# Two PSUM banks in one VectorE pass: the cosine products of a rotary embedding in a six-layer attention kernel

**Profiler page.** One profiled execution on the slowest core, in us unless ns is written; L12 is line 12 of the kernel. 1 busy time (PEld: TensorE's weight loads), 2 busy tenths in 40 slices (PEclk: granted clock), 3 DMA queues, 4 the chain that ended last, 5 costly groups with the idle time before them and its releaser, 6 DMA issues. The chain is left out here.

```text
span 3509.0 us, 86803 instructions
## 1 busy us (share of the span) xinstructions
PE 3147.5 (90%) x31200; PEld 2454.7 (70%) x31200; DVE 3098.7 (88%) x5343; ACT 2607.1 (74%) x4730; POOL 2023.9 (58%) x1430
## 2 busy tenths in 40 slices
PE   8999798998999998989998999898899998998996
PEld 6777576776767766767766777676677676676774
DVE  6666899999999999999999999989989999999995
ACT  4444587877877787877778777878878787787774
POOL 2222666665666665666656666666666666666662
PEclk9999899999999999999999999999999999999998
DMA  3000000000000000000000000000000000000000
GB/s 106 0 0 0 23 1 0 0 0 0 30 0 0 0 0 0 30 0 0 0 0 0 30 0 0 0 0 6 24 0 0 0 0 6 2 0 0 0 0 24
DMA packets 8625, 24.77 MB, mean 7 GB/s; under 512 B 1310, under 2 KB 3100, under 8 KB 7708
## 3 DMA queue, kind: packets, MB, share of 16 engines
q1 hardware_dynamic: 8172, 24.23, 2.0%
q10 hardware_dynamic: 432, 0.26, 0.0%
HBM read 22.39 MB, written 2.10 MB: 7 GB/s over the span
## 5 line engine op out<-in xcount | busy, mean ns | idle before, releaser
L988 POOL TENSOR_TENSOR rcos<-rcos,rsin 128x512 f32<-128x512 f32 x768 | 986.6, 1307 | 709.6 <-DVE rsin L1065 709.6
L1007 POOL TENSOR_TENSOR rcos<-rcos,rn 128x1024 f32<-128x1024 f32 x384 | 747.8, 1968 | 340.3 <-DVE rn L1093 340.3
L861 ACT ACTIVATE sq<-psum 128x512 f32<-128x512 f32 x768 | 457.9, 596 | 235.0 <-PE psum L700 203.7
L1065 DVE TENSOR_TENSOR rcos<-psum,tab 128x512 f32<-128x512 f32 x768 | 524.7, 683 | 46.1 <-ACT sq L861 41.5
L713 PE MATMUL psum<-ident_sb,rcos 128*128 128x128 f32 x3072 | 469.3, 276 | 97.3 <-DVE x L1119 80.5
L698 PE MATMUL psum<-wqkv_hi,xs_hi 128*128 128x512 f32 x1152 | 540.4, 469 | 18.0 <-DVE xs_lo L1035 18.0
L713 PEld LDWEIGHTS psum<-ident_sb,rcos 128*128 128x128 f32 x3072 | 374.5, 141 | 234.2 <-DVE x L1119 103.2
L1065 DVE TENSOR_TENSOR rsin<-psum,tab 128x512 f32<-128x512 f32 x768 | 522.6, 680 | 0.0
L869 ACT COPY bd<-pT 32x512 f32<-32x512 f32 x768 | 470.9, 613 | 12.6 <-DVE pT L1054 5.2
L750 PE MATMUL psum<-bd,v_sb 128*64 128x128 f32 x6144 | 380.1, 277 | 102.3 <-ACT bd L869 101.3
L1072 DVE TENSOR_REDUCE ss<-sq 128x16 f32<-128x1024 f32 x384 | 460.1, 1198 | 0.0
(11 more groups left out here) (117 smaller groups left out, 5623.5 us busy)
## 6 DMA issues: line engine op xcount, KB each, us to landing
wqkv_sb<-wqkv_dram SPq DMA_DIRECT2D x6, 1536.0 KB, 6.0
wout_sb<-wout_dram SPq DMA_DIRECT2D x6, 512.0 KB, 3.8
out_dram<-xin SPq DMA_DIRECT2D x8, 256.0 KB, 2.0
w_sb<-w_dram SPq DMA_DIRECT2D x6, 341.0 KB, 6.4
xin<-xT_in_dram SPq DMA_DIRECT2D x1, 1792.0 KB, 9.5
w_raw<-wi_dram SPq DMA_DIRECT2D x5, 256.0 KB, 2.7
w_raw<-wo_dram SPq DMA_DIRECT2D x5, 256.0 KB, 3.0
w_sb<-w_dram SPq DMA_DIRECT2D x6, 128.0 KB
```

The costliest lines, as they stand in the source:

```text
L861: nc.scalar.activation(sq[:, c, :], psum[:, b, :], ACT.Square).then_inc(sq_done, 1)
L988: last = nc.gpsimd.tensor_tensor(c[:, :, own], c[:, :, own], s[:, :, other], ALU.add)
L1007: nc.gpsimd.tensor_tensor(t, t, rn[:, j % 2, HEADS * qk:HEADS * (qk + 1)].unsqueeze(2).to_broadcast([P, HEADS, HD]), ALU.mult).then_inc(re ...
L1065: last = nc.vector.tensor_tensor(dst.rearrange("p (h e) -> p h e", e=HD), src, tab[:, t:t + 1, :].to_broadcast([P, 8, HD]), ALU.mult)
```

**Old kernel.**

- time, median of 3: 3510.05 us
- profiled execution: time, span: 3510.81 us, 3509.0 us
- granted TensorE clock, mean: 0.991
- busy: TensorE / VectorE / ScalarE / GpSimd: 90% / 88% / 74% / 58%
- L1065, 768 cosine products: 524.7 us, 683 ns each
- L1065, 768 sine products: 522.6 us, 680 ns each
- VectorE waiting for ScalarE's squares at L1065: 41.5 us

**Computes.**

```python
def attn_layer(x, Wqkv, qs, ksc, Wo):          # 16 heads of 64, window 32
    q, k, v = split(x @ Wqkv)                   # 3 x 1024 columns
    q = l2norm(q) * qs
    k = l2norm(k) * ksc
    q = q * cos * scale + rotate_half(q) * sin * scale
    k = k * cos / scale + rotate_half(k) * sin / scale
    return local_attention(q, k, v) @ Wo        # softmax over the window

for i in range(6):
    x = attn_layer(shift_tokens(x), ...) + x
    x = ffn_layer(shift_tokens(x), ...) + x
```

**Modification.**

`rotary` is called once for q and once for k, instead of once for each bank. It waits until both squares are done, multiplies two adjacent banks (1024 columns) with the cosine table in one instruction, and then makes the two sine products, one bank each; each of these frees its bank. Instructions per tile on VectorE: four cosine and four sine products before, two and four after.

```diff
-                def rotary(it, j, c):
+                def rotary(it, j, qk):
                     n = it * GT + j
-                    if c == 0:
+                    if qk == 0:
                         dve.wait_ge(kadd_done, known(n))
-                    b = a_ring.bank(("qkv", j, c))
-                    dve.wait_ge(sq_done, known(n * 4 + c + 1))
-                    src = psum[:, b, :].rearrange("p (h e) -> p h e", e=HD)
-                    for dst, t in ((rcos[:, j % 2, c, :], 2 * (c // 2)), (rsin[:, c, :], 2 * (c // 2) + 1)):
-                        last = nc.vector.tensor_tensor(
-                            dst.rearrange("p (h e) -> p h e", e=HD), src,
-                            tab[:, t:t + 1, :].to_broadcast([P, 8, HD]), ALU.mult)
-                    last.then_inc(a_free[b], 1)
+                    own = slice(2 * qk, 2 * qk + 2)
+                    b = a_ring.bank(("qkv", j, 2 * qk))
+                    assert a_ring.bank(("qkv", j, 2 * qk + 1)) == b + 1
+                    dve.wait_ge(sq_done, known(n * 4 + 2 * qk + 2))
+                    nc.vector.tensor_tensor(
+                        rcos[:, j % 2, own, :].rearrange("p c (h e) -> p (c h) e", e=HD),
+                        psum[:, b:b + 2, :].rearrange("p c (h e) -> p (c h) e", e=HD),
+                        tab[:, 2 * qk:2 * qk + 1, :].to_broadcast([P, HEADS, HD]), ALU.mult)
+                    for c in range(2):
+                        nc.vector.tensor_tensor(
+                            rsin[:, 2 * qk + c, :].rearrange("p (h e) -> p h e", e=HD),
+                            psum[:, b + c, :].rearrange("p (h e) -> p h e", e=HD),
+                            tab[:, 2 * qk + 1:2 * qk + 2, :].to_broadcast([P, 8, HD]), ALU.mult).then_inc(a_free[b + c], 1)
...
                         if has_front(it):
                             rotary(it, j, 0)
-                        if has_front(it):
-                            rotary(it, j, 1)
...
                             sum_squares(j, 0)
-                            rotary(it, j, 2)
-                            rotary(it, j, 3)
+                            rotary(it, j, 1)
```

**Effect.** Run time went up by 3.2%.

The changed kernel takes 3624.33 us, median of 4 runs (3623.9 to 3624.74), against 3510.49 us for the kernel before beside it: ratio 1.0322, 95% interval 1.0309 to 1.0335. That is 114 us, or 2.4 us in each of the 48 turns. The granted TensorE clock is 0.990 (0.991 before), so the clock has no part in it.

A forecast was written before the change was run, and what follows sets the result against it. The prediction took VectorE to bound the layers: late starts 2.7, less pass starts 0.8, less 1.0 us taken back, gives +0.9 us a turn, x 48 turns = +43 us: 3553 us, range 3520 to 3592 us.

The forecast's parts named there:

- VectorE sets the pace: In the layers VectorE has nearly no idle time, so work removed from it and waits added to it both count.
- the first tile's late start: First cosine product of q in a turn's first tile: waiting for the second square starts it 1.1 us later.
- taken back, 1.0 us a turn: VectorE's 50.0 us of waiting for TensorE's attention output (L1119): a later VectorE finds it ready, 1.0 us a turn less.
- late starts: First cosine product of q, waiting for the second square: 2.7 us a turn added, the fourth tile giving nothing.
- the late starts of the second and the third tile: First cosine product of q in these tiles: the second square ends 0.6 and 1.0 us after VectorE's old start.
- the saved pass starts: Cosine products on VectorE: two take 1.20 us, one wide about 1.10; 0.10 us x 8, 0.8 us a turn less.
- The way to the faster side: Squares' lateness hangs on VectorE, so its shorter cycle and other engines' slack swallow all waits: 3472 us; chance of faster 0.07.

**Why the prediction was right in its direction and wrong in its size.**

**The main cause.** The 1024-column cosine pass takes two PSUM banks, so it can't begin until ScalarE has squared the second of them (the second square), and with nothing but that wait added to the separate passes the kernel took 3641.83 us, 131 us more than before. VectorE's idle time before the cosine product rose from 41.5 to 200.8 us in the changed kernel. The wide passes themselves gave 17.5 us back; the sum is the measured +114 us (3510.49 to 3624.33 us), where +43 us were forecast.

**Right: VectorE sets the pace, and the first tile's late start.** The forecast was slower, since the second square of the first tile ends 1.1 us after VectorE began there. The wait there grew by 1.11 us (0.74 to 1.85), and the way into that tile from 19.75 to 20.86 us. That VectorE sets the pace holds for the first three tiles of a turn; in the fourth VectorE waited for ScalarE's guess of the norms (0.55 us), for the exponentials (0.69 us) and for TensorE (0.64 us) before the change already.

**Wrong: "taken back, 1.0 us a turn".** This step failed and is the largest error. The prediction took all of VectorE's 50.0 us of waiting for the attention output as slack, as if TensorE and ScalarE ran ahead on their own, and subtracted it from the late starts. The timeline before has two such waits in a turn. One of 0.27 us stands ahead of the first tile, and it is still there after the change. One of 0.54 us stands ahead of the second tile. That one did go (the total fell by 23.8 us to 26.2 us), but the 0.6 us forecast for the second tile were counted from the start behind that wait, so its end was in them already and was subtracted twice. And slack of this kind is small: with the wait for the second square put into the first tile alone, a start that is 1.11 us late cost 0.91 us a turn (3554.68 us). The 0.54 us went, and 0.35 us of waiting for the attention output came up one tile later: 0.2 us is swallowed. The attention output comes later because its own inputs do: ScalarE waits for VectorE's sums (28.8 us before the change, 92.9 us after) ahead of the copies that TensorE needs for it.

**Right in size, without a reason: the late starts of the second and the third tile.** The prediction compared VectorE's old start with the square's old end, got 0.6 and 1.0 us for these tiles, and added them to the first tile's 1.1 us. Measured, the waits made these starts 0.56 and 1.02 us later. But it gave no reason why the three add up: if the squares stayed where they were in time, a VectorE that is 1.1 us late from the first tile would find the later ones done. That the sum came out is luck. They add up because the squares come later as VectorE does. VectorE's norms start GpSimd's norm product of q; TensorE's first transpose of the tile (transpose 0, of that q) waits for the product; the projection of the next tile's second bank (project 1) stands behind transpose 0 in TensorE's order; and the second square stands behind project 1. Before, the first pass of a tile needed only the first square, which stands ahead of transpose 0; the second square was needed 1.2 us later, and in the third tile the chain was met with 0.2 us to spare (the square done at 1548.49, the pass at 1548.71). The change moved that need to the head of the tile and so closed the chain upon VectorE, which now sits idle for 1.06 and 1.05 us there. Two runs cut this chain. With the second square moved ahead of transpose 0, these two waits vanished, and the wide passes cost 44 us instead of 114 (3549.52 against 3505.95 us). With GpSimd's product in halves, so that transpose 0 waits for the first alone, the waits fell to 0.5 us and the time from 3624.33 to 3584.42 us. What makes up the other 0.5 us is read from the traces and wasn't cut by a run.

**Wrong in size: the saved pass starts.** They were put at 0.10 us each, from a sum of squares that gave way after 1.10 us; another in the same trace gave way after 1.13 us (1503.94 to 1505.07). The wide cosine pass took 1.14 us at the head of a tile and 1.13 for k, against 1.20 for two: 0.06 to 0.07 us, 0.5 us a turn instead of 0.8. The Trainium skill, Vector Engine (DVE) Microarchitecture Reference, section "Measured stream behaviour on trn2", puts the fixed part of an instruction at about 75 ns; the trace agrees roughly, with 60 to 70 ns saved for each pass dropped. Even that isn't all worth time: with the wide pass only where the squares are ready (144 passes, about 9 us less work) the kernel took 3510.17 us, as before. In the fourth tile the saving went into a longer wait for ScalarE's guess of the norms (5.7 us in all), and in the third the square ended only as the pass was due. In the changed kernel the fourth tile's 0.1 us is lost in the same way (26.4 to 31.9 us), which leaves 0.4 us a turn.

**The sum, us a turn, forecast and measured:** late starts +2.7 and +2.7; pass starts -0.8 and -0.4; taken back besides -1.0 and 0; sum +0.9 and +2.3.

**The way to the faster side** that the prediction named, in which the squares come earlier as VectorE does, was the right dependence with the wrong sign: the squares do hang on VectorE, and that is why the wait recurs instead of being swallowed.

**Not tried:** the wide pass waiting for the projections alone and not for the squares. ScalarE and VectorE would then read the same bank at the same time. The Trainium skill, PSUM — Partial Sum Buffer, section "PSUM bank collisions raise a hardware error", says that two engines must not access one bank in the same partitions at once, reads included; no run here shows it.

**What to carry to other kernels.**

Merging two passes saves one start (0.06 us here), but the merged pass waits for the later of its inputs; compare that input's arrival with the start of the first pass, not of the second. Then ask what the input itself waits for: if it hangs, through other engines, on the engine that waits, a delay isn't swallowed by their slack but comes round again in each tile. Slack read from one wait in the trace (here 50.0 us) is worth only what stays when its own producers are late too, and it is counted once: an offset read from a start that stands behind that wait has it in already.

**What the runs showed of the hardware.**

One VectorE pass over two adjacent PSUM banks was no dearer than two passes over one bank each: the distance to the next start was 1.13 to 1.14 us, against 1.20 us for two. Its mean duration was 1218 ns, against 1198 ns for a sum of squares of the same width out of SBUF.

A small VectorE pass took as long as GpSimd's instruction beside it. The rows show the same 128x128 copy, once as GpSimd's sum ends and once with the sums running (timeline of the changed kernel):

```profile
1549.07 1.30 POOL L988 TENSOR_TENSOR rcos<-rcos,rsin 128x512 f32<-128x512 f32 x1
...
1550.32 0.22 DVE L1030 CAST xs_hi<-x 128x128 fp32r x1
...
1568.55 2.50 POOL L988 TENSOR_TENSOR rcos<-rcos,rsin 128x512 f32<-128x512 f32 x2 [1.44 <-DVE rsin L1070]
...
1570.13 1.00 DVE L1030 CAST xs_hi<-x 128x128 fp32r x1 [0.27 <-issue]
```

The copy takes 0.22 us at 1550.32, when GpSimd's sum ends at 1550.37, and 1.00 us at 1570.13, ending at 1571.13 just after GpSimd's at 1571.05. The Trainium skill, SBUF — State Buffer, section "SBUF: two separate sides", describes a port pair shared by VectorE and GpSimd: a GpSimd instruction and a VectorE instruction in a two-port mode (or with two SBUF inputs) lock each other out of it for a whole instruction. These rows agree with it, if the copy runs in such a mode, but no run isolated it.
